# Feed-forward products of two items in every second step of a transformer kernel

### What is the reference?

```python
for i in range(L):                                  # L = 2
    h = layernorm(x, ln1_g[i], ln1_b[i])
    ...                                             # masked attention, 16 heads
    x = x + y @ wo[i] + bo[i]
    h2 = layernorm(x, ln2_g[i], ln2_b[i])
    x = x + jax.nn.gelu(h2 @ w1[i] + b1[i], approximate=False) @ w2[i] + b2[i]
```

### What does the change do?

For the items 2 to 25 the feed-forward products of an even item are held back by a step and done in the same step as those of the odd item behind it. So the odd steps 5 to 27 have two items in them, eight GELUs behind one table load, and the even steps 4 to 26 have none. h2T and the GELU buffer are doubled. The second item's expansion goes into the same banks when the first one's GELUs have read them, at j = 9 and 10; the contractions are at j = 10 and 11, into the two halves of ma_ps; the weighing of the heads 4 to 7 moves from j = 9 to j = 10 in such a step. VectorE adds both results at the end of the step.

```diff
+FIRST_PAIRED, LAST_PAIRED = 2, 25
+def paired(o):
+    return FIRST_PAIRED <= o <= LAST_PAIRED
+def ffn_step(o):
+    return o + 3 if paired(o) and o % 2 == 0 else o + 2
...
+        self.ffn = [item_at(o) for o in (s - 3, s - 2) if item_at(o) is not None and ffn_step(o) == s]
...
 VectorE, end of the step
-            if w.last is not None:
-                e = w.last
-                dve.wait_ge(sem("w2_mm"), e.o + 1)
+            for n, e in enumerate(w.ffn):
+                dve.wait_ge(sem("w2_mm"), w.ffn[-1].o + 1)
                 dve.wait_ge(sem("b2_add"), e.o + 1)
-                dve.tensor_tensor(x_of(XR, e.b), ma_ps[:, 0:2 * P], x_of(XR, e.b), ALU.add).then_inc(sem("ffn_out"), 1)
+                dve.tensor_tensor(x_of(XR, e.b), ma_ps[:, n * T:(n + 1) * T], x_of(XR, e.b), ALU.add).then_inc(sem("ffn_out"), 1)
...
 ScalarE
-                if j == 8 and w.last is not None:
-                    a = w.last
-                    if due(a.o):
-                        act.wait_ge(sem("w2_mm"), a.o)
-                    for c in range(NCH):
+                if j == 8:
+                    for a in w.ffn:
+                        if due(a.o - 1):
+                            act.wait_ge(sem("w2_mm"), a.o - 1)
+                        for c in range(NCH):
...
 TensorE
+        def expand(a, m):
+            for c in range(2):
+                last = pe.matmul((ma_ps, mb_ps)[m][:, c * T:(c + 1) * T], w1[a.l][:, (2 * m + c) * P:(2 * m + c + 1) * P],
+                                 h2T[a.p][:, :], start=True, stop=True)
+            last.then_inc(sem("u_mm"), 1)
+        def contract(e, n):
+            for t in range(2):
+                for c in range(NCH):
+                    last = pe.matmul(ma_ps[:, n * T + t * P:n * T + (t + 1) * P], gel[e.p][:, c, t * P:(t + 1) * P],
+                                     w2[e.l][:, c, :], start=(c == 0), stop=(c == NCH - 1))
+            last.then_inc(sem("w2_mm"), 1)
...
+                    for m in range(2):
+                        expand(w.ffn[0], m)
+                if j == 9 and len(w.ffn) == 2:
+                    pe.wait_ge(sem("gelu"), 4 * w.ffn[0].o + 2)
+                    expand(w.ffn[1], 0)
+                if j == 10 and len(w.ffn) == 2:
+                    pe.wait_ge(sem("gelu"), 4 * w.ffn[0].o + 4)
+                    expand(w.ffn[1], 1)
+                if j == (10 if len(w.ffn) == 2 else 9) and w.cur is not None:
                     weigh(w.cur, 1)
                 if j == 9 and w.next is not None:
                     turn_maxima(w.next, 0)
...
+                if j == 10 and len(w.ffn) == 2:
+                    pe.wait_ge(sem("gelu"), 4 * w.ffn[1].o + 2)
+                    contract(w.ffn[0], 0)
+                if j == 11 and len(w.ffn) == 2:
+                    pe.wait_ge(sem("gelu"), 4 * w.ffn[1].o + 4)
+                    contract(w.ffn[1], 1)
+                if j == 12 and len(w.ffn) == 1:
+                    pe.wait_ge(sem("gelu"), 4 * w.ffn[0].o + 4)
+                    contract(w.ffn[0], 0)
```

More of the change, by code:

```diff
@@ L112, in __init__ @@
         self.router = oldest if oldest is not None and oldest.l == 1 else None
-        self.pre_waits = self.pre is not None and self.last is not None and self.pre.l == 1 and self.pre.b == self.last.b
+        self.ffn = [item_at(o) for o in (s - 3, s - 2) if item_at(o) is not None and ffn_step(o) == s]
+        self.pre_waits = self.pre is not None and self.pre.l == 1 and ffn_step(first_layer(self.pre.b)) == s
 def first_layer(b):
@@ L171, in _build @@
     hn2 = sb("hn2", [P, 2, P])
-    h2T = sb("h2T", [P, T])
-    gel = sb("gel", [P, NCH, T])
-    w_in = gel[:, :, :].rearrange("p k t -> p (k t)").rearrange("p (n c) -> p n c", c=P)
+    h2T = [sb(f"h2T{p}", [P, T]) for p in range(2)]
+    gel = [sb(f"gel{p}", [P, NCH, T]) for p in range(2)]
+    w_in = gel[0][:, :, :].rearrange("p k t -> p (k t)").rearrange("p (n c) -> p n c", c=P)
     fin = sb("fin", [P, 2, P])
@@ L216, in _build @@
     yg = probs[:, :, :].rearrange("p a (b c) -> p (a b) c", c=P)
-    cand = gel[:, :, :].rearrange("p a b -> p (a b)")
+    cand = gel[0][:, :, :].rearrange("p a b -> p (a b)")
     onehot = parts[:, 0:2, :].rearrange("p a b -> p (a b)")
@@ L913, in step @@
                     act.wait_ge(sem("hn2_mm"), a.o + 1)
-                    if due(2 * a.o):
-                        act.wait_ge(sem("u_mm"), 2 * a.o)
-                    act.activation(h2T[:, :], mb_ps[:, 0:T], ACT.Identity, scale=cols[:, 4, a.l:a.l + 1],
+                    if due(2 * (a.o - 1)):
+                        act.wait_ge(sem("u_mm"), 2 * (a.o - 1))
+                    act.activation(h2T[a.p][:, :], mb_ps[:, 0:T], ACT.Identity, scale=cols[:, 4, a.l:a.l + 1],
                                    bias=cols[:, 5, a.l:a.l + 1]).then_inc(sem("h2T"), 1)
-                if j == 8 and w.last is not None:
-                    a = w.last
-                    if due(a.o):
-                        act.wait_ge(sem("w2_mm"), a.o)
-                    for c in range(NCH):
[L923 to L926, removed]
+                if j == 8:
[3 more added lines that the diff above has]
+                        for c in range(NCH):
+                            act.wait_ge(sem("u_mm"), 2 * a.o + 1 + c // 2)
+                            src = (ma_ps, mb_ps)[c // 2]
+                            act.activation(gel[a.p][:, c, :], src[:, (c % 2) * T:(c % 2 + 1) * T], ACT.Gelu,
+                                           bias=cols[:, 7 + c, a.l:a.l + 1]).then_inc(sem("gelu"), 1)
                 if j == 13 and w.post is not None:
@@ L1081, in step @@
                     last.then_inc(sem("hn2_mm"), 1)
-                if j == 8 and w.last is not None:
-                    a = w.last
+                if j == 8 and w.ffn:
                     if w.post is not None:
@@ L1088, in step @@
                     else:
[L1089 to L1096, removed]
+                        pe.wait_ge(sem("attn_out"), w.last.o + 1)
+                    pe.wait_ge(sem("h2T"), w.last.o + 1)
+                    for m in range(2):
[7 more added lines that the diff above has]
+                if j == (10 if len(w.ffn) == 2 else 9) and w.cur is not None:
                     weigh(w.cur, 1)
@@ L1116, in step @@
                             pe.wait_ge(sem("qk32"), w.next.o + 1)
+                    elif not w.ffn:
+                        pe.wait_ge(sem("h2T"), w.last.o + 1)
                     pe.wait_ge(sem("yn"), a.o + 1)
@@ L1123, in step @@
                     a = w.post
-                    if w.last is not None:
-                        pe.wait_ge(sem("ffn_out"), w.last.o + 1)
+                    if w.ffn:
+                        pe.wait_ge(sem("ffn_out"), w.ffn[-1].o + 1)
                     pe.wait_ge(sem("yT"), a.o + 1)
```

### Where does the old version spend its time?

The page is one execution under the profiler, slowest core; times in us unless marked ns, Lnnn a source line. Parts: engine busy times, 40 slices in busy tenths (PEclk is TensorE's granted clock), DMA queues, the critical chain, the costliest instruction groups (busy, mean ns, idle before and its releaser), DMA issues.

```text
span 1005.3 us, 19481 instructions
## 1 busy us (share of the span) xinstructions
PE 726.2 (72%) x6571; PEld 513.5 (51%) x6572; DVE 621.3 (62%) x1776; ACT 580.6 (58%) x1147; POOL 483.4 (48%) x765
## 2 busy tenths in 40 slices
PE   0137897888888989988998888989888764019700
PEld 0114465656566666666666666666565553019600
DVE  0346676757777767787777767878776226304445
ACT  0514576767776667777777777777867522003323
POOL 2123333434555554656565554656453674740074
PEclk9997999999999999999999999999999876558955
DMA  4152245552222222322222222223220000143224
GB/s 106 31 147 70 73 161 156 147 147 74 69 61 76 66 62 61 76 66 62 80 62 61 78 64 66 74 64 81 73 65 27 2 1 0 52 104 82 57 62 105
DMA packets 82723, 74.67 MB, mean 74 GB/s; under 512 B 26048, under 2 KB 70080, under 8 KB 82624
## 3 DMA queue, kind: packets, MB, share of 16 engines
q1 hardware_dynamic: 80576, 69.23, 26.4%
q0 software_dynamic: 2048, 4.20, 1.6%
HBM read 47.38 MB, written 25.23 MB: 72 GB/s over the span
## 4 chain that ended last, share of the span: by engine, by line
PE 51%; DVE 9%; POOL 9%; DMA 8%; issue 8%; ACT 8%; SPq 6%; POOLq 0%; ACTq 0%; DVEq 0%
PE pv_ps L984 10%; PE sm_ps L962 7%; PE ma_ps L1105 6%; DVE maxes L779 4%; PE st_ps L972 4%; POOL xbuf_d L283 3%; PE st_ps L970 3%; POOL probs L288 3%; PE mb_ps L1057 3%; PE sm_ps L515 3%; PE ma_ps L1093 3%; DMA q_stack<-nm_rows 2%; DMA k_stack<-k_parts_d 2%; SPq L550 2%; PE mb_ps L1093 2%
## 5 line engine op out<-in xcount | busy, mean ns | idle before, releaser
L779 DVE TENSOR_REDUCE maxes<-sm_ps 128x2 f32<-128x512 f32 x512 | 336.9, 679 | 75.5 <-PE sm_ps L962 72.8
L872 ACT ACTIVATE probs<-st_ps 128x512 f32<-128x512 f32 x512 | 290.5, 600 | 147.8 <-PE st_ps L972 144.8
L962 PE MATMUL sm_ps<-k_stack,q_stack 113*128 113x256 bf16 x1024 | 196.6, 279 | 60.9 <-DVE maxes L779 40.4
L970 PE MATMUL st_ps<-q_stack,k_stack 116*128 116x128 bf16 x512 | 114.7, 224 | 45.0 <-ACT probs L872 28.5
L962 PEld LDWEIGHTS sm_ps<-k_stack,q_stack 113*128 113x128 bf16 x1024 | 89.0, 98 | 100.9 <-DVE maxes L779 70.2
L984 PE MATMUL pv_ps<-probs,v_pad 128*32 128x256 f32 x2048 | 138.8, 389 | 0.2 <-ACT probs L872 0.2
L972 PE MATMUL st_ps<-q_stack,k_stack 116*128 116x256 bf16 x512 | 138.7, 274 | 0.0
L971 PE MATMUL st_ps<-q_stack,k_stack 116*128 116x128 bf16 x512 | 112.3, 219 | 0.0
L970 PEld LDWEIGHTS st_ps<-q_stack,k_stack 116*128 116x128 bf16 x512 | 50.3, 98 | 88.7 <-ACT probs L872 50.8
L654 POOL TENSOR_TENSOR rest<-qk,parts 128x512 f32<-128x512 f32 x32 | 37.0, 1156 | 114.2 <-ACT parts L909 114.2
L631 POOL TENSOR_TENSOR rs_post<-mv_post,eps_mh 128x2 f32<-128x2 f32 x32 | 6.3, 196 | 177.3 <-DVE mv_post L705 177.3
(11 more groups left out here) (171 smaller groups left out, 1498.3 us busy)
## 6 DMA issues: line engine op xcount, KB each, us to landing
k_stack<-k_parts_d SPq DMA_DIRECT2D x64, 144.0 KB
q_parts_d<-parts SPq DMA_DIRECT2D x32, 192.0 KB, 2.1
k_parts_d<-parts SPq DMA_DIRECT2D x32, 192.0 KB, 2.6
q_stack<-q_parts_d SPq DMA_DIRECT2D x64, 96.0 KB
k_stack<-k_parts_d SPq DMA_DIRECT2D x64, 96.0 KB
q_stack<-q_parts_d SPq DMA_DIRECT2D x64, 64.0 KB
k_parts_d<-parts SPq DMA_DIRECT2D x32, 96.0 KB, 2.7
k_stack<-k_parts_d SPq DMA_DIRECT2D x64, 48.0 KB
```

Source lines behind the costliest of these rows:

```text
L779: dve.tensor_reduce(maxes[w.next.p][:, j, :], sm_ps[j % 2][:, :, :], AX.X, ALU.max).then_inc(sem("maxed"), 1)
L872: act.activation(probs[:, j % 8, :], st_ps[j % 2][:, :, :].rearrange("p a b -> p (a b)"), ACT.Exp, scale=SCALE).then_inc(sem("exp"), 1)
L962: last = pe.matmul(bank[:, a, :], qst[item.p][rows, h, a * P:(a + 1) * P], kst[item.p][rows, h, a * P:a * P + T], start=True, stop=True)
L970: pe.matmul(bank[:, 0, 0:P], k[rows, h, 0:P], q[rows, h, 0:P], start=True, stop=True)
```

### What were the times without the change?

| | |
|---|---|
| time, median of 3 (range) | 1010.34 us (1009.6 to 1011.45) |
| profiled execution, its own time / its span | 1007.14 / 1005.3 us |
| busy: TensorE / VectorE / ScalarE / GpSimd | 726.2 / 621.3 / 580.6 / 483.4 us |
| one even step (401.41 to 423.31 us) | 21.90 us |
| one odd step (423.31 to 445.22 us) | 21.91 us |
| granted TensorE clock, both of these steps | 1.00 |

### Did it help?

| | before | after |
|---|---|---|
| time, median (range) | 1009.97 us (1005.57 to 1011.45, 4 runs) | 1052.16 us (1050.2 to 1062.73, 4 runs) |
| span of the profiled run | 1005.3 us | 1051.3 us |
| from the output product of step 3 to that of step 27 | 542.79 us | 581.53 us |
| of it the 12 even steps / the 12 odd steps | 267.03 / 275.76 us | 240.70 / 340.83 us |
| TensorE's waits for DMA in the odd steps | 3.59 us | 22.53 us |

A forecast was written before the change was run, and what follows sets the result against it. TensorE was taken to bound the kernel, 19.49 us of a 21.90 us step. Light steps about -2.2 us and heavy steps +3.4 gave +1.2 a pair, +14 for twelve, less some for double counting: 1021 us, range 1009 to 1031.

The forecast's parts named there:

- The table loads are not on the path: Every second step, one pair of table loads, 2 x 1.28 us on ScalarE: saving them was claimed to be worth nothing by itself.
- A light step is 2.2 us shorter: Even steps without feed-forward products: some 0.4 us of expansion and all 1.79 us of contraction won, a step of 19.7.
- The sum of a pair is that of its two steps: One even plus one odd step: about -2.2 and +3.4 us, so a pair costs +1.2 us, twelve pairs +14 us.
- A heavy step costs 3.4 us more: Odd steps with two items' products: 3.52 us of products added, earlier stalls of about 2.2 us replaced, a step of 25.3.
- The second expansion's wait: Odd steps: the second expansion waits for a table load and the first GELUs, TensorE idle 0.9 us or so.
- The waits for maxima ahead of the second expansion's other half: Odd steps: scores 12 and 13 wait about 1 us for maxima, as before the change.
- I take off some for waits counted twice: Whole kernel: the +14 us for twelve pairs was lowered for waits possibly counted twice, giving 1021 us.
- The range: Kernel time 1009 to 1031 us; chances faster 0.14, same 0.10, slower 0.76.

### Why was the prediction wrong?

Predicted were 1021 us (1009 to 1031) and slower; measured were 1052.16. The sign was right, the size and the range were not.

The main cause of the measured outcome: the kernel has a way through DRAM that starts in one step and is needed at the head of the next. The parts of queries and keys are stored to DRAM and copied back into the stacks, from which the scores are made, and the rows of maxima follow behind them. It takes 20.5 to 23.6 us from the start of a step, about 21.3 in the median. Steps of 21.9 us just cover it. The change makes every second step, the one left without feed-forward products (light), 19.7 us long; TensorE gains 2.2 us there and then stands at the start of the next step, the one with the products of two items (heavy), until the DMA lands: 22.5 us in twelve steps where it was 3.6. When the copies of heads 0 to 7 were made from the item before's data in DRAM (as much work, on other data), and so had not to wait for the stores of their own step, the changed kernel took 1016.10 us instead of 1052.16. The same edit on the kernel before gave 12.7 us (998.24 us), and only 2.4 us in the changed steps of the profiled runs, where it gave the changed kernel 24.1.

Step by step:

- *The table loads are not on the path.* Right. With the 48 loads of these steps gone from the kernel before (Identity in place of GELU) the time was 1010.77 against 1010.9 us. The Trainium skill, page "ScalarE: Activation LUTs", section "What ACT_TABLE_LOAD costs", gives 1283 ns for a load and some 1380 ns more for a drain. The traces agree on the load (1.283 us) and show none of the rest: in the kernel after, the GELU ahead of a load ends at 457.51, the load starts at 457.52 and the exponential behind it at 458.81.
- *A light step is 2.2 us shorter, 19.7 us, and not by all of the 3.52 us of products that leave it, since the expansion fills time in which VectorE is behind.* Right as to the engines: 19.73 us where the granted clock was 1.00, and TensorE's transpose waits 1.05 us for VectorE there. Wrong as to what it is worth, see the next point.
- *The sum of a pair is that of its two steps.* This is the step that failed. It took for granted that a step may begin when the engines' work of the last one ends. The prediction looked at TensorE, VectorE and ScalarE inside a step, and never at when the stacks for the next one land. It was to be read in the trace of the kernel before, where the rows of the maxima were issued at 416.83 (SyncE's timeline) and TensorE used them at 423.08 (chain of waits):

  ```profile
  416.83 0.75 SPq L573 DMA_DIRECT2D q_stack<-nm_rows  x1
  423.08 0.06 PE st_ps L970
  ```

  In the kernel after, the same transfer was issued at 433.80 and landed 5.3 us later. By an estimate with this 5.3 us, the landing in the kernel before was near 422.15, so under a microsecond was spare in a step that the change was to shorten by 2.2. The prediction's sum put this wait at nothing; the runs showed 22.5 us of it in the heavy steps. The kernel before even had some of these waits, 2.91 us in step 5. The proof that a short step alone makes the wait is the kernel before with the even items' products cut and no pairing: its even steps became 14.9 us shorter in all, its odd steps 11.1 us longer, and its time stayed at 1.0022 of the kernel before; with the copies made early the same cut gave 24 us.
- *A heavy step costs 3.4 us more, 25.3 us; its old waits are replaced, not filled.* Right in kind, too small: 25.84 us with the copies made early, +3.9 us, and 25.97 in most heavy steps of the changed kernel itself with their first wait taken off. The second expansion's wait was 0.96 us, as forecast. The waits for maxima ahead of the second expansion's other half were 0.57 and 0.33 us, as forecast. What was undersized are the added products themselves: 3.52 us were taken from their durations in the kernel before, but by the chain of waits the second expansion took 1.13 + 0.86 us for 1.73 and the first contraction 1.98 for 1.79, 0.45 us more together. Over twelve steps the miss is 6 us. The load ahead of the GELUs is about 1.3 us of each heavy step: with Identity in place of GELU in the changed kernel, and so without a load there, a heavy step fell from 26.0 to 24.7 us and the kernel to 1036.78 us. The prediction had 0.9 us for it, the idle time ahead of the second expansion.
- *I take off some for waits counted twice.* Nothing was to be taken off. The engines' part as forecast was +14 us, and with the copies made early on both sides the change cost 17.9 us (17.1 in steps 4 to 27, 2.9 of them still waits for DMA). That the engines' part of it comes to the 14 us of the forecast is luck in part: by steps at a granted clock of 1.00 a pair costs 19.73 + 25.84 - 2 x 21.9 = 1.8 us, 21 us for twelve. The rest was given back by steps at a lower clock, of which the unpaired kernel had more: its 24 steps lie 14.8 us above 24 x 21.9, those of the changed kernel 6.5 us above 12 x 45.57 and their one wait. The remaining 21.6 us of the 38.7 in these steps, more than half, are the way through DRAM. 15.5 of them are the waits themselves: the changed kernel had 18.4 us more of them than the kernel before (22.7 to 4.3), and with the copies made early still those 2.9 us more (4.1 to 1.2). The rest fits a slower clock behind the longest waits: the steps 5, 21 and 23 lie 2.5, 2.7 and 1.7 us above 25.84 us and their own wait.
- *The range.* Its upper end, 1031, only had room for errors on the engines.

The Trainium skill, page "DMA: Bandwidth & Descriptors", section "Anatomy of one DMA — SWDGE (gpsimd) path", puts a fixed cost of about 2 us on a DMA that GpSimd issues, most of it the receipt of the write in the target memory. The stores here are issued by SyncE; the profile of the kernel after has 2.1 to 2.4 us in the median from their issue to their landing, and the copies behind them wait for it.

What stays open: which of the seven transfers (six copies and the rows of maxima) holds the next step up, and why the stores sometimes land later. In the kernel after the waits end with the rows of maxima, but in the unpaired kernel with the cut products mostly with a copy of keys (10.8 us of waits against 5.3). The last store took 2.25 us in one light step of the kernel after (issued at 428.42) and 4.06 us in another (622.20). Five light steps with stores that late hold 15.8 of the 22.5 us of waits, so how large the loss is hangs on them too; that there is one in nearly every light step doesn't.

### What carries over to other kernels?

In a software pipeline the length of a step is set by the engines and, beside them, by every transfer that starts in one step and is needed at the head of the next. Before work is moved from one step to another, read when such a transfer is issued and when its data is used; the margin, not the mean length, says how short a step may get. Take it from the worst step, as the transfers don't always land equally fast. Two unequal steps then cost more than two equal ones: the short one waits for the transfer, and the long one is as long as its work. And a load or an instruction on an engine that later idles is no cost to be saved; replacing GELU by Identity would have told that in one run.

### What did the runs show of the hardware?

A long stand of TensorE can be paid for twice. In step 21 of the kernel after it waited 3.86 us for the DMA. The rows are the wait and the 7 us behind it; the third number from the right is the granted TensorE clock:

```profile
core 0: us, PE busy (x) PEld busy (x) DVE busy (x) ACT busy (x) POOL busy (x), PEclk, DMA share, GB/s
578.84:583.00 4.16, 0.71 (x4) 0.52 (x4) 1.16 (x5) 0.92 (x2) 1.90 (x5) 0.89 0.40 102
583.00:590.00 7.00, 6.59 (x42) 4.46 (x43) 3.16 (x12) 3.24 (x7) 0.88 (x2) 0.57 0.10 30
```

The granted clock was 1.00 until late in the wait, then 0.50 (the lower of the two levels, 1.2 GHz) from 583.34 to 587.84, and 1.00 (2.4 GHz) again from 589.34 on. The step took 32.40 us: 25.84 of a heavy step, 3.86 of wait, and 2.7 more. Waits of 0.4 to 2.8 us (steps 7, 9, 11, 15, 17, 19, 25, 27) left a step of 26.0 us when the wait is taken off, and show nothing of the kind. So not every such wait is paid for twice: behind the 2.76 us wait of step 9 the granted clock stayed at 1.00.

The unpaired kernel in which the even items' products are cut, with its copies where they were, shows a lower clock behind a wait of 2.49 us that ended at 379.66 (first row; the second row is an undisturbed even step, columns as above):

```profile
379.00:390.00 11.00, 9.52 (x86) 6.48 (x87) 7.66 (x23) 6.61 (x15) 4.83 (x7) 0.84 0.17 40
447.99:468.29 20.30, 17.46 (x177) 11.29 (x177) 16.92 (x47) 16.51 (x33) 14.18 (x23) 1.00 0.28 70
```

The clock is also lower in single steps with no wait for DMA ahead of them: undisturbed steps of the kernel before take 21.9 us at 1.00, and others, with the same work, 23.3 to 23.7 us at 0.93. In one of these (466.21 to 489.90) it was 0.50 from 484.91 to 486.61, and shortly ahead of that TensorE was busy for 2.13 of 3.4 us (479.81 to 483.21); but in an undisturbed step it was busy for 2.04 us in the same place (436.00 to 439.40), and the clock stayed at 1.00. So what sets the fall off stays open. In the unpaired kernel with the cut products some 4 us of the even steps' gain went there: its even steps lie 8.5 us above 12 x 20.3 us, those of the kernel before 4.2 us above 12 x 21.9.
